# One set of statistics for two norms, and an input loaded in four transfers

**Profile.** The page is one execution under the profiler, slowest core; times in us unless marked ns, Lnnn a source line. Parts: engine busy times, 40 slices in busy tenths (PEclk is TensorE's granted clock), DMA queues, the critical chain, the costliest instruction groups (busy, mean ns, idle before and its releaser), DMA issues. The chain is left out here.

```text
span 451.3 us, 6489 instructions; the slowest of 8 cores (444.2 to 451.3 us)
## 1 busy us (share of the span) xinstructions
PE 402.4 (89%) x2318; PEld 269.2 (60%) x2318; DVE 301.3 (67%) x501; ACT 254.5 (56%) x580; POOL 237.8 (53%) x132
## 2 busy tenths in 40 slices
PE   1699969579999989999997978999899999899997
PEld 1343426256858566675876866544464456787785
DVE  4393568989999899989998895660446024844541
ACT  1368757548778685877786676333364343443222
POOL 0194037298698989879797995220132004222520
PEclk9999899889999999999998996999999999999999
DMA  6878502002014100101526562000000000000000
GB/s 147 221 233 271 152 3 83 23 6 54 3 35 153 36 25 13 48 1 46 57 101 159 194 230 88 1 1 1 0 0 2 0 0 0 1 1 13 13 0 25
DMA packets 29350, 27.53 MB, mean 61 GB/s; under 512 B 14359, under 2 KB 24166, under 8 KB 29318
## 3 DMA queue, kind: packets, MB, share of 16 engines
q1 hardware_dynamic: 29318, 27.11, 21.6%
HBM read 25.50 MB, written 0.56 MB: 58 GB/s over the span
## 5 line engine op out<-in xcount | busy, mean ns | idle before, releaser
L1401 POOL TENSOR_TENSOR one_st<-one_brow,one_xa 128x1024 f32<-128x1024 f32 x32 | 75.2, 2355 | 9.1 <-DMA one_brow<-rows_b 5.1
L1148 DVE TENSOR_TENSOR_SCAN one_st<-ps,one_st 128x512 f32<-128x512 f32 x64 | 74.5, 1205 | 0.0
L1416 POOL TENSOR_TENSOR one_y<-one_y,one_st 128x1024 f32<-128x1024 f32 x29 | 68.6, 2364 | 0.0
L547 PE MATMUL ps<-one_wqkv,one_hT 128*128 128x512 f32 x96 | 47.9, 626 | 2.3 <-ACT one_sm L801 2.3
L547 PEld LDWEIGHTS ps<-one_hid,one_w 128*128 128x128 f32 (+1 forms) x384 | 43.3, 179 | 4.6 <-issue 2.2
L547 PE MATMUL ps<-one_hid,one_w 128*128 128x128 f32 (+1 forms) x384 | 45.2, 276 | 0.9 <-ACT one_hid L801 0.9
L801 ACT ACTIVATE ps<-one_dt 128x512 f32<-128x512 f32 x64 | 36.6, 605 | 3.9 <-DVE one_st L1148 3.9
L1386 POOL TENSOR_TENSOR one_qk<-one_qk,one_scratch 128x1024 f32<-128x1024 f32 x8 | 18.9, 2361 | 35.8 <-DVE one_scratch L1070 35.8
L183 ACT ACT_TABLE_LOAD x26 | 33.4, 1283 | 5.6 <-PE ps L1702 3.9
L801 ACT ACTIVATE one_sm<-ps,one_nmax 128x256 f32<-128x256 f32 (+1 forms) x64 | 27.6, 457 | 14.5 <-DVE one_nmax L1226 14.5
L1070 DVE TENSOR_TENSOR one_st<-one_st,ps 128x1024 f32<-128x1024 f32 x29 | 35.1, 1210 | 0.2
(11 more groups left out here) (216 smaller groups left out, 862.0 us busy)
## 6 DMA issues: line engine op xcount, KB each, us to landing
one_brow<-rows_b SPq DMA_DIRECT2D x16, 256.0 KB, 3.7
one_wqkv<-in_L_ffn_wqkv SPq DMA_DIRECT2D x2, 1536.0 KB, 8.6
one_w<-in_L_ffn_w SPq DMA_DIRECT2D x2, 1364.0 KB
one_w<-in_L_ffn_w SPq DMA_DIRECT2D x2, 640.0 KB
one_in_w<-in_L_attn_in_w SPq DMA_DIRECT2D x1, 1024.0 KB, 8.1
one_wo<-in_L_ffn_wo SPq DMA_DIRECT2D x2, 512.0 KB, 6.9
two_wq<-in_L_attn_Wq SPq DMA_DIRECT2D x1, 1024.0 KB, 8.4
two_w1t<-in_W_turned SPq DMA_DIRECT2D x1, 1024.0 KB, 15.1
```

The lines of the kernel that those rows point to most:

```text
L547: return pe.matmul(out, lhsT, rhs, start=first, stop=last)
L1148: nc.vector.tensor_tensor_scan(s, decay[:, i % 2, :], s, 0.0, ALU.mult, ALU.add).then_inc(scanned, 1)
L1401: nc.gpsimd.tensor_tensor(st[:, slot:slot + 2, :], row, xa[:, 2 * half:2 * half + 2, :], ALU.mult)\
L1416: nc.gpsimd.tensor_tensor(rows, rows, st[:, slot:slot + 2, :], ALU.add).then_inc(y_added, 1)
```

**Starting point.**

| what | value |
|---|---|
| times, three runs | 451.72, 463.87, 476.22 us (median 463.87) |
| the profiled execution's own time | 453.11 us |
| its span, slowest core (7) | 451.3 us |
| spans of the eight cores | 444.2 to 451.3 us |
| busy share of the span: TensorE, VectorE, ScalarE, GpSimd | 89%, 67%, 56%, 53% |
| first 10 us: TensorE, VectorE busy | 0.00, 3.56 us |
| 10 to 15 us: TensorE, VectorE busy | 1.96, 4.31 us |
| 20 to 35 us: TensorE busy | 15.00 us |
| start of the first scaling of queries and keys on GpSimd | 37.11 us |
| issue of the whole input (512 KB) on SyncE's queue | at 0.74 us, 0.45 us long |
| issue of the 64 KB key scales, the last load of the rope group | at 11.32 us, 1.53 us long |

**Task.**

```python
def _layernorm(x, axis=-1, eps=1e-05):
    m = jnp.mean(x, axis=axis, keepdims=True)
    v = jnp.var(x, axis=axis, keepdims=True)
    return (x - m) / jnp.sqrt(v + eps)
...
# layer 0, state-space branch (x is already normed)
mu = x.mean(-1, keepdims=True)
var = ((x - mu) ** 2).mean(-1, keepdims=True)
normed = (x - mu) * jax.lax.rsqrt(var + 1e-05) * norm_w + norm_b
xz = normed @ in_w + in_b          # then a convolution of 4 taps, SiLU, rates, a scan of 16 states
...
xn = _layernorm(x, axis=-1)
x = x + _L0_attn_ref(xn, ...) + _L0_ffn_ref(xn, ...)   # state space; two layers of local attention and FFN
xn = _layernorm(x, axis=-1)
x = x + _L1_attn_ref(xn, ...) + _L1_ffn_ref(xn, ...)   # linear attention; routed FFN
```

**Patch.** The input is loaded as four transfers of one token tile each, with a semaphore each, and VectorE takes the statistics of a tile when it has landed. The second norm is no longer computed from the first. Its mean is that of the first, and with v the variance of the input, both inverse roots come from one set of statistics: of v + eps for the first norm, of v (1 + eps) + eps squared for the second. One ScalarE step takes the roots of both, and both norms are written from the raw input, the second one first. On TensorE and on ScalarE the transposes and evictions of the first norm move behind those of the second.

```diff
--- before.py
+++ after.py
@@ -328,8 +328,8 @@
     oT = sb("oT", [P, FC, P])
     stat = sb("stat", [P, NT, 6])
     mv = sb("mv", [P, NT, 2])
-    var = sb("var", [P, NT])
-    rstd = sb("rstd", [P, NT])
+    var = sb("var", [P, 2 * NT])
+    rstd = sb("rstd", [P, 2 * NT])
     ssq = sb("ssq", [P, 2, NH])
     rnorm = sb("rnorm", [P, 2, NH])
     nmax = sb("nmax", [P, PAIRS, 2])
@@ -426,7 +426,8 @@
         return weights.rearrange("(c p) n -> p c n", p=P)
 
     x_rows = w["L0_attn_x"].rearrange("b (t p) h -> b p t h", p=P)
-    loads = {"x": [(xs[:], x_rows[0])], "ident": [(ident, const("ident"))]}
+    loads = {f"x{t}": [(xs[:, t], x_rows[0][:, t])] for t in range(NT)}
+    loads["ident"] = [(ident, const("ident"))]
     for l in range(DEPTH):
         loads[f"qkv{l}"] = [(wqkv[l][:], wide(w["L0_ffn_wqkv"][l]))]
         loads[f"wo{l}"] = [(wo[l][:], wide(w["L0_ffn_wo"][l]))]
@@ -459,7 +460,7 @@
         (small_b[64:64 + DTR, :], w["L0_attn_dtr_b"].unsqueeze(1)),
     ]
     loads["ssm_out"] = [(out_w[:], wide(w["L0_attn_out_w"])), (w2[1][LAST + 1:LAST + 2, UC - 1], w["L0_attn_out_b"].unsqueeze(0))]
-    ORDER = ("x", "ident", "ssm_in", "conv", "qkv0", "rope", "window", "ssm_rates", "wo0", "ffn0", "qkv1", "wo1", "ffn1",
+    ORDER = ("x0", "x1", "x2", "x3", "ident", "ssm_in", "conv", "qkv0", "rope", "window", "ssm_rates", "wo0", "ffn0", "qkv1", "wo1", "ffn1",
              "ssm_out")
     assert set(ORDER) == set(loads)
     loaded = {group: sem("loaded_" + group) for group in ORDER}
@@ -561,6 +562,8 @@
             pe.wait_ge(opening["zn"], NT)
             for c in range(HC):
                 turn(MB, ("zT", c), lambda t: zs[:, t, c * P:(c + 1) * P], NT)
+            for t in range(NT):
+                features(0, t)
             MB.emptied(pe, ("zT", HC - 1))
             loads_done(pe, "ssm_in")
             ssm_project("xb", 0)
@@ -733,8 +736,6 @@
             close(last, FB)
 
         loads_done(pe, "ident")
-        for t in range(NT):
-            features(0, t)
         ssm_inputs()
         project(0, 0, "qkv")
         ssm_project("z", IC, range(2))
@@ -1032,9 +1035,6 @@
         tables.hold(ACT.Exp)
         act.wait_ge(memset_done, 1)
         inverse_root(rstd[:], var[:], opening["var"], 1, rstd_ready)
-        for t in range(NT):
-            features(0, t)
-        inverse_root(rstd[:], var[:], opening["var"], 2, rstd_ready)
         ssm_inputs()
         square(0, 0, 0)
         square(0, 0, 1)
@@ -1080,15 +1080,26 @@
             step(last)
             nc.vector.tensor_scalar(var[:, cut], mv[:, cut, 1], LN_EPS, None, ALU.add).then_inc(ready, 1)
 
-        def norm_rows(src, dst, tiles, signal):
+        def norm_rows(src, dst, tiles, signal, roots=rstd):
             for t in tiles:
-                nc.vector.tensor_scalar(dst[:, t, :], src[:, t, :], mv[:, t, 0:1], rstd[:, t:t + 1],
+                nc.vector.tensor_scalar(dst[:, t, :], src[:, t, :], mv[:, t, 0:1], roots[:, t:t + 1],
                                         ALU.subtract, ALU.mult).then_inc(signal, 1)
 
-        def opening_norm(src, dst, signal, count):
-            norm_statistics(src, range(NT), prepare, opening["var"])
-            dve.wait_ge(rstd_ready, count)
-            norm_rows(src, dst, range(NT), signal)
+        def opening_norms():
+
+            for t in range(NT):
+                loads_done(dve, f"x{t}")
+                last = nc.vector.bn_stats(stat[:, t, :], xs[:, t, :])
+            prepare(last)
+            for t in range(NT):
+                last = nc.vector.bn_aggr(mv[:, t, :], stat[:, t, :])
+            prepare(last)
+            nc.vector.tensor_scalar(var[:, 0:NT], mv[:, :, 1], LN_EPS, None, ALU.add)
+            nc.vector.tensor_scalar(var[:, NT:], mv[:, :, 1], 1.0 + LN_EPS, LN_EPS * LN_EPS, ALU.mult, ALU.add)\
+                .then_inc(opening["var"], 1)
+            dve.wait_ge(rstd_ready, 1)
+            norm_rows(xs, zs, range(NT), opening["zn"], rstd[:, NT:])
+            norm_rows(xs, xs, range(NT), opening["xn"])
 
         def convolve():
 
@@ -1297,7 +1308,7 @@
             norm_statistics(xs, [t], chain, var_ready)
 
         def norm_ends(l, t):
-            dve.wait_ge(rstd_ready, 3 + l * NT + t)
+            dve.wait_ge(rstd_ready, 2 + l * NT + t)
             norm_rows(xs, xs, [t], n_ready)
 
         def hidden(l, t, b):
@@ -1326,11 +1337,8 @@
         prepare = Chain(dve, setup_chain)
         prepare(dve.memset(pick3[:], 0.0))
         prepare(dve.memset(bc3[:], 0.0))
-        loads_done(dve, "x")
-        opening_norm(xs, xs, opening["xn"], 1)
+        opening_norms()
         loads_done(dve, "ident")
-        dve.wait_ge(opening["xn"], NT)
-        opening_norm(xs, zs, opening["zn"], 2)
         for i in range(3):
             nc.vector.tensor_copy(pick3[32 * i:32 * i + NS, :], ident[0:NS, 0:NS])
         nc.vector.tensor_copy(ident_bf[:], ident)
```

**Outcome.** Slower: a run takes 1.8% more time than it did.

The changed kernel took 461.5 us in the median of nine runs (457.73 to 482.27), the kernel before 464.37 us in the median of ten (451.72 to 488.99). The ratio is taken over the executions close to the fastest of each kernel, which of the ten before are the two of 451.72 and 452.46 us alone, and is 1.0176 with a 95% interval of 1.0114 to 1.0238: the changed kernel is 1.8% slower, although its median is the lower one. The profiled executions of the two kernels were granted different TensorE clocks, and this is the subject of what follows. That of the changed kernel took 459.7 us.

What follows compares the result with a forecast made beforehand. The opening chain from input landing through norms, transposes and eviction to the 16 matmuls was taken as the bound. 4.6 us gained, less 1.1 and 0.5, left 3.0 us: from 451.7 to 449 us, 0.6% less, range 445 to 465 us.

Steps and rivals of the forecast that it cites:

- The statistics: Opening, VectorE: one round of statistics, mostly taken while the input lands, has the second norm done 4.6 us earlier, near 10.3 us.
- The costs of moved work: Opening, before the first matmuls: the first norm's transposes cost about 1.1 us, and later parameter loads for the eviction 0.5 us.
- The gain to the end: Whole kernel: the 3.0 us left from the opening lies on the path and is carried to the end.
- The step that failed: From opening to end: nothing behind stage one waits for a fixed time, so all 3.0 us is kept.
- The rival that I named: GpSimd's rope tables, loaded 1.4 us later, delay query and key scaling and attention: about 453 us, 1.4 us slower; no separate chance.

Runs made afterwards that it cites:

- the repeated run: The changed kernel, unedited, run again on the same chip beside the kernel before: full-clock cores 444.1 us against 446.6 us, median 483.18 us against 453.49 us.

**Why the prediction was right where it was, and why it missed.**

**The main cause.** The 1.8% is a loss of TensorE's clock, and not of work or waits. On the cores of the changed kernel that lost it, the granted clock went to 0.81 at 17.7 to 20.1 us and came back to 1.00 at 181 us. Their spans average 455.5 us, against 443.4 us for cores of the same kernel that kept a mean clock of 0.98. That is 12.1 us, four times the gain. The two executions before that the 1.8% is measured against took 451.72 and 452.46 us, and the profiled one, at 453.11 us, had all cores at 0.97 to 0.99. One fallen pair of cores sets the time, as the metric is the slowest core, and 25 of 27 executions of the changed kernel had one. In 160 us at 0.81 about 30 us of TensorE's clock are lost (160 x 0.19), and only 12 us of time: TensorE's busy time in 60 to 100 us grew from 29.16 to 32.41 us of 40, with waits left beside it.

**The change brings the fall.** On one chip, with both kernels run in the same rounds, 28 of 60 pairs of cores of the changed kernel fell and none of 208 of the kernel before and copies of it. With only the compute held back by 5 to 6 us, 4 of 56 showed something like it, and the time was that of the kernel before (ratio 1.001). With the kernel before and only the order of the transposes changed, none of 48 fell. So with the loads where they are the early start of the compute decides, and an unbroken stream of transposes and matmuls does not bring the fall by itself. With the changed kernel and a pause of 1.5 us between its two sets of transposes, which also delays the matmuls by 1.5 to 2 us, one of 24 fell; so the fall may need both, which no run excludes.

**What about the early start.** It is not the time since launch: with loads and compute both begun 8.2 us later, 23 of 28 pairs fell. With 32 matmuls at full rate from 13 us on and no weights landing beside them, none of 28 fell. With the weights issued at 15.25 us, beside the matmuls, 9 of 24 fell. These three runs were made on chips where the changed kernel itself was not run. The reading that I hold likeliest is that the clock may fall where TensorE's first matmuls at full rate run for several microseconds beside the 1.5 MB of attention weights, which stream in at about 300 GB/s. On a fallen core of the changed kernel they did so from 13 us to the fall; with the order alone changed, matmuls began at 18.25 us, met 348 GB/s in 18 to 21 us, and the clock held. In the kernel before the first matmuls, during that stream, ran at half the rate (4 in 18 to 21 us on its slowest core, where the changed kernel does 9 in 15 to 18 us), though the trace gives the granted clock as 1.00 in both stretches. That reading is argued, not shown, and some rows stand against it. In one execution of the changed kernel a core that fell ran its matmuls beside 246 and then 311 GB/s, and one that did not fall beside 250 and 327 GB/s. With the pause between the transposes matmuls ran for six microseconds beside 233 and 317 GB/s and the clock held. And streams of 275 GB/s beside full-rate matmuls at 24 to 28 us brought no fall in the kernel before.

**A rival that no run takes apart** is how closely the eight cores start together. In the profiled executions their matmuls began within 0.3 to 0.8 us of each other where falls were many (12.5 to 13.2 us in the changed kernel, 20.8 to 21.1 us with everything later), and within 1.5 to 2.6 us where they were few or none (15.6 to 17.8 us before, 18.0 to 19.4 us with the compute held back, 16.3 to 18.9 us with the order alone changed); with the loads later they began within 1.2 us, and 9 of 24 fell. It is not enough by itself: with the pause the cores started within 0.5 us and with no weights beside the matmuls within 0.7 us, and one of 24 and none of 28 pairs fell.

On this the Trainium skill, "TensorE: Matmul & The Clock Gate", section "Part 1: The HAM clock gate", tells of a limiter for peak current that takes a whole die to 13/16 of the clock, 1.95 GHz, within about 5 to 20 us once three of its cores run dense matmuls, and holds it while the load lasts. The trace agrees in the level (0.81) and in the delay after the matmuls start (5 to 8 us here). It differs in the rest, and the measurement decides: eight cores ran dense matmuls in the kernel before at a mean of 0.98, the opening falls came in pairs of cores, with whole dies near 0.81 in only five executions, and the clock came back at 181 us in the midst of the same work.

**The statistics.** I expected the second norm to be done 4.6 us earlier, near 10.3 us. It was done at 8.79 us on the slowest core, 6.1 us earlier than on the slowest core before, as the input landed sooner there. In the kernel before the first transposes began between 7.9 and 10.1 us depending on the core, and I had read the latest. At the middle of the eight cores the second norm came 4.5 us earlier. Over all cores the matmuls start at 12.5 to 13.2 us instead of 15.6 to 17.8 us, about 3.6 us earlier at the middle.

**The costs of moved work.** I took 1.1 us off for the first norm's transposes, which now stand ahead of the matmuls, and 0.5 us for parameters that land later. The matmuls begin 4.03 us after the second norm is done on the slowest core, and did 2.90 us after; the 1.13 us are the 1.1 us of the transposes. The 0.5 us was not seen there: ScalarE did wait 3.94 us for its biases, but TensorE was busy with the moved transposes meanwhile and waited 0.24 us. A later load, the convolution's biases, held the convolution until 17.85 us; it had not been in the sum.

**The gain to the end.** 3.0 us at an unchanged clock was near the mark: cores at full clock took 444.1 and 443.7 us against 446.6 and 446.8 us in the same rounds, 2.5 and 3.1 us less. That the size fits is in part luck: the sum was taken from one core, the latest to start, where the matmuls came 5.0 us earlier and not 3.0; at the middle of the eight cores they came 3.6 us earlier, and 3.0 us in the repeated run whose gain at the end was 2.5 us.

**The step that failed** is the one that carried the 3.0 us of the opening to the end of the kernel, on the words that nothing behind the opening waits for a fixed time. That took TensorE's clock as given and put the effect of the earlier start on it at nothing. In its place the runs showed the fall to 0.81 for some 160 us, worth 12.1 us on each core that had it, so that 449 us was forecast, 0.6% less, and 1.8% more was measured. Durations from one trace hold only at the clock at which they were taken. The range, drawn wide because of the spread of times, held the median of 461.5 us by luck, without having the reason for it.

**The rival that I named**, that the later load of the rope tables holds up the scaling of queries and keys and with it attention, did not bite. The tables started 1.4 us later, as feared, at 23.36 us, but the scaling of queries and keys started at 33.41 us instead of 37.11 us.

**What stays open.** Six of the ten times of the kernel before in the first measurement are 464 to 467 us, 12 us and more over its best, the same step as this fall, where the later fall would give 470 us and more. Their clocks are not on record. It may be that there the kernel before fell as well, in most of its executions; then the change did not bring the fall in that measurement, and at an equal clock the medians (461.5 and 464.37 us) would differ by the 3 us in favour of the change. This is argued, not shown; that the change brings the fall is shown by the repeated runs alone.

**What to carry to other kernels.**

Before an opening is moved forward on all cores, plan to look at the granted clock of every core after the change, before any wait is read, and suspect what TensorE's first full-rate matmuls run beside. An earlier start that gained 3 us cost 12 us here on a core whose clock went down. Compare kernels core by core at the same mean clock; a ratio of whole times mixes the gain of the work with the loss of the clock.

**What was not expected of the hardware.**

The granted clock has a level of 0.81 beside 1.00 and 0.50 (the last in 32 to 34 us of the run without the weight stream, where TensorE had stood idle since 28 us), and pairs of cores go to it together. The stay has nearly the same length wherever it starts, some 160 us: on traced cores of the changed kernel from 17.8 to 181.2 us and, in the repeated run, from 17.7 to 177.2 us, with everything later from 26.5 to 189.1 us, and in the later fall from 248.0 to 407.2 us. At 0.81 a stream of twelve matmuls of 512 columns took 6.56 us and not 5.31 us. The frequency of the fall differs from one measurement to the next: 43 of 48 pairs, then 28 of 60 for the same kernel. The late fall after 240 us, worth 24 us in the kernel before (470 against 446 us), comes to both kernels.
